# A hardware loop in place of straight-line code over the expert tiles of a mixture-of-experts stage

**Profiler page.** One profiled execution on the slowest core, in us unless ns is written; L12 is line 12 of the kernel. 1 busy time (PEld: TensorE's weight loads), 2 busy tenths in 40 slices (PEclk: granted clock), 3 DMA queues, 4 the chain that ended last, 5 costly groups with the idle time before them and its releaser, 6 DMA issues. The chain is left out here.

```text
span 1375.1 us, 36333 instructions
## 1 busy us (share of the span) xinstructions
PE 1097.5 (80%) x12786; PEld 729.3 (53%) x12966; DVE 1014.5 (74%) x1759; ACT 638.5 (46%) x1196; POOL 644.1 (47%) x464
## 2 busy tenths in 40 slices
PE   1557988989889889898898998999688615999961
PEld 0323555556556556556555655666477503666631
DVE  5727997999899799799799979999467522444424
ACT  3423654655555555555565555555365401333310
POOL 0053763683584385376368348434366462000152
PEclk9657999999999999999999999999889757999986
DMA  7024222321521512422232152130197022111223
GB/s 247 14 61 133 48 56 71 96 51 38 139 59 29 139 39 55 127 49 56 64 103 52 38 136 56 31 74 14 53 344 260 33 98 78 57 61 59 67 85 107
DMA packets 99048, 116.08 MB, mean 84 GB/s; under 512 B 45198, under 2 KB 79055, under 8 KB 98639
## 3 DMA queue, kind: packets, MB, share of 16 engines
q1 hardware_dynamic: 88270, 86.92, 23.4%
q10 hardware_dynamic: 7552, 18.51, 4.0%
q0 software_dynamic: 3072, 8.39, 2.0%
HBM read 43.61 MB, written 30.80 MB: 54 GB/s over the span
## 5 line engine op out<-in xcount | busy, mean ns | idle before, releaser
L802 DVE TENSOR_REDUCE part_max<-mx 128x1 f32<-128x427 f32 x768 | 420.3, 592 | 76.5 <-PE mx L582 74.9
L707 ACT ACTIVATE prob<-sc 128x512 f32<-128x512 f32 x640 | 348.2, 595 | 202.7 <-PE sc L570 199.3
L902 POOL TENSOR_TENSOR prob_lo<-prob 128x1024 bf16<-128x1024 f32 x128 | 249.1, 1946 | 291.9 <-ACT prob L707 291.9
L582 PE MATMUL mx<-K,Q 128*128 128x427 bf16 x768 | 240.3, 353 | 47.3 <-issue 19.1
L611 PE MATMUL pv<-VV,prob_lo 128*128 128x65 bf16 x2560 | 272.2, 196 | 0.0
L814 DVE TENSOR_TENSOR prob_lo<-prob 128x1024 bf16<-128x1024 f32 x192 | 267.1, 1391 | 6.6 <-ACT prob L707 6.6
L609 PE MATMUL pv<-VV,prob 128*128 128x65 bf16 x2560 | 271.0, 194 | 0.8 <-POOL prob_lo L902 0.6
L610 PE MATMUL pv<-VV,prob 128*128 128x64 bf16 x2560 | 271.0, 194 | 0.0
L609 PEld LDWEIGHTS pv<-VV,prob 128*128 128x128 bf16 x2560 | 241.9, 100 | 31.2 <-issue 1.1
L570 PE MATMUL sc<-Q,K 65*128 65x512 bf16 x640 | 246.8, 386 | 10.0 <-issue 4.0
L610 PEld LDWEIGHTS pv<-VV,prob 128*128 128x128 bf16 x2560 | 239.4, 98 | 25.5 <-issue 0.8
(11 more groups left out here) (186 smaller groups left out, 1855.8 us busy)
## 6 DMA issues: line engine op xcount, KB each, us to landing
we<-in_w_exp ACTq DMA_DIRECT2D x16, 768.0 KB, 6.2
q32s<-q SPq DMA_DIRECT2D x128, 64.0 KB, 2.0
Q<-next_q_hi SPq DMA_DIRECT2D x32, 256.0 KB, 3.6
attention_out<-o_out SPq DMA_DIRECT2D x64, 128.0 KB, 2.0
o_in<-attention_out SPq DMA_DIRECT2D x16, 512.0 KB, 6.0
expert_inputs<-zeros SPq DMA_DIRECT2D x7, 768.0 KB, 5.5
expert_outputs<-zeros SPq DMA_DIRECT2D x7, 768.0 KB, 7.4
VV<-next_v SPq DMA_DIRECT2D x16, 322.5 KB, 3.4
```

What stands on the lines that cost most here:

```text
L582: ins = pe.matmul(mx[:, bank, 0:pl.width], Q1[a][:, c * QC + qt * P:c * QC + (qt + 1) * P], K1[a][:, k0:k0 + pl.width], start=True, stop=True)
L707: act.activation(prob[:, s % PRING, j, :], sc[n % 2][:], ACT.Exp, scale=HD ** -0.5).then_inc(exp_done, 1)
L802: dve.tensor_reduce(part_max[:, b_ % 2, qt, h:h + 1], mx[:, pl.part_banks(qt, h)[0]:pl.part_banks(qt, h)[-1] + 1, 0:pl.width], mybir.AxisL ...
L902: pool.tensor_tensor(prob_lo[:, s % PRING, 0:g, :], prob[:, s % PRING, 0:g, :], hi_half(prob[:, s % PRING, 0:g, :])[:, :, 1::2], ALU.subtr ...
```

**Old kernel.**

- time, median of 3 runs: 1374.19 us (1372.84 to 1376.95)
- the profiled execution, its own time: 1376.95 us
- its span, mean granted clock: 1375.1 us, 0.916
- PE, PEld, DVE, ACT, POOL busy: 80%, 53%, 74%, 46%, 47%
- expert tiles, first transpose to last down matmul: about 1128 to 1360 us

**Computes.**

```python
x = x + xattn(layernorm(x), ctx_1024, ctx_1024, _lenS2, ...)      # 2048 tokens x 256, 16 heads, up to 1601 keys
x = x + ffn(layernorm(x), gate_w, w1, w2, w3)

def ffn(xf, gate_w, w1, w2, w3):                                   # 8 experts, d_ff 512, top 2
    probs = softmax(einsum('td,ed->te', xf, gate_w))
    weights, idx = top_k(probs, 2)
    weights = weights / sum(weights)
    x1 = silu(einsum('td,efd->tef', xf, w1))
    x3 = einsum('td,efd->tef', xf, w3)
    out_all = einsum('tef,edf->ted', x1 * x3, w2)
    return einsum('tkd,tk->td', take_along_axis(out_all, idx[:, :, None], axis=1), weights)
```

**Change tried.** The code for tiles 1 to 38, written out on each of PE, ACT, DVE and SP, becomes a loop of 5 turns of 6 tiles (`TURN` = 6, `TURNS` = (39 - 2) // 6 - 1 = 5), which covers tiles 1 to 30, followed by straight code for tiles 31 to 38. Inside the loop, `q` is a register, so the semaphore thresholds, the addresses of loads and stores and the index of the owner's number are computed from it at run time; `need` takes its second branch there. At the start of each turn TensorE loads two owners' numbers in place of carrying one over. GpSimd's program does not use `body` and is as before, and so are the data, the buffers and the order of operations on each engine.

```diff
@@ -1315,7 +1315,10 @@
         stored = sem("stored")
 
         def body(program, engine):
-            program(0, range(1, MT), True)
+
+            with engine.Fori(0, TURNS) as q:
+                program(q, range(1, TURN + 1), False)
+            program(TURNS, range(1, MT - TURNS * TURN), True)
 
         with nc.Block() as block:
             @block.sync
```

**Effect.** The kernel now needs 0.61% more time.

The loop takes 1383.44 us in the median (1380.78 to 1387.7, 5 runs) beside 1374.78 us for the kernel before (5 runs): a ratio of 1.0061, with a 95% interval of 1.0037 to 1.0086. The change costs 8.7 us.

What follows compares the result with a forecast made beforehand. TensorE was taken as the bound where the loop acts; 1374 + 12 for four jumps + 3 for thresholds - 6 back from holes gave 1383 us, 8 times in 10 between 1357 and 1400.

Steps and rivals of the forecast that it cites:

- TensorE bounds the stage: Expert loop: TensorE, busy 49.63 of 50 us at full granted clock, sets the time, so what matters is what stops it.
- Each backward jump costs 3.1 us: TensorE at the expert loop's four backward jumps: each turn's code fetched anew, nearly the attention loop's price, 12 us in all.
- 0.1 us per tile for thresholds from registers: Looped tiles: thresholds computed ahead of some ten waits per tile cost 0.1 us for each of 30 tiles, 3 us.
- The first hole: Chain's hole of 18.5 us ahead of the loop, while GpSimd's scatters or gathers run: it stays.
- The two late ones: Holes of 15.7 and 19.0 us in the tiles left straight: if from late code, one may shrink; 6 us back on average.
- The sum: Whole kernel: 1374 + 12 for jumps + 3 for thresholds - 6 from the holes = 1383 us.
- the credit of 6: Straight tiles after the loop: 6 us regained on average, as a shorter program might shrink one of two holes there.
- The strongest other side: Tail's code has arrived when gathers start, both holes there vanish, loaded jumps nearly free: 1374 + 10 - 34 = 1350 us.
- jumps within loaded code are nearly free: Expert loop's backward jumps: almost no cost once their code is loaded, a condition of the 1350 us case.
- That side's sum: Whole kernel if both holes in the straight tail vanish: 1374 + 10 - 34 = 1350 us.

**Why the forecast time was right and two of its terms were not.**

The main cause of the 8.7 us is TensorE's own instruction stream, which stops at the turns' boundaries and runs slower inside the turns. In the profiled executions it cost 5.1 us at four backward jumps, 2.6 us in 24 tiles within turns, and 0.8 us at the loop's exit. With the loop on TensorE alone and straight code on the three other engines, the kernel took 1.0062 times the time of before, the full loop 1.0061 times.

- **TensorE bounds the stage: right.** Before, it was busy 49.63 of 50 us at the full granted clock; any stop of it is lost. After, 366 matmuls fit where 390 did.

- **Each backward jump costs 3.1 us, because a turn of six tiles is fetched anew: wrong.** This is the step that failed. The price was taken from the attention loop, where five of its six jumps stop TensorE for 15.6 us. The expert loop's jump costs 1.27 us of a tile's time, so four cost 5.1 us and not 12. Code is not fetched again: TensorE's instruction queue moved 2 packets in 140 us where straight code drew 12, and none from 1180 to 1290 us, which holds all four jumps. With a body of twelve tiles it moved none in the whole second turn, at the same stop of 1.21 us. The Trainium skill, in "Runtime: NRT & Kernel Launch", section "Instruction fetch mechanics", says that a taken branch whose target lies outside the current window of two pages forces a fetch of the target's page first. The same section puts TensorE's instruction memory at 128 KiB, refilled in blocks of 16 KiB; the packets here agree with the block (0.20 MB in 12 packets). On the window the measurement decides: a jump back over twelve tiles, 12 / 2.6 = 4.6 packets of straight code, drew no fetch.

- **What set the attention loop's jump apart was in the trace of the kernel before.** Its jumps lie about 112 us apart, and in four turns of it, from 345.8 to 792.6 us, the same queue moved 52 packets, 13 a turn, where six expert tiles are 2.3 packets of straight code. In each of its six stops one packet moved:

```profile
q8 instruction: 52, 0.85, 0.8%
```

```profile
q8 instruction: 1, 0.02, 2.0%
```

The first line is those four turns, the second the stop from 453.9 to 456.9 us. So that loop does fetch its body anew in each turn, and the expert loop does not. How much of the 3.1 us is the fetch was not tried.

- **What the 1.27 us are instead.** Cutting the straight code into turns, with no loop, already puts 0.55 us on the tile at each turn's top: TensorE loads two owners' numbers there, one after the other, ahead of its first matmul, while everywhere else one load is hidden behind queued work. Five loops of a single turn each, so a loop's end and entry that no jump crosses backward, add 0.32 us. The remaining 0.4 us came with the jump that is taken and the register arithmetic of a turn's start, which were not separated; whether the 0.32 us is all in the jump's price is not shown either, as a loop that goes on has no entry there. Moving the second load behind the first six matmuls took the tiles across the jumps from 5.77 to 5.95 us down to 5.04 to 5.33 and the one after the exit from 5.39 to 4.67.

- **0.1 us per tile for thresholds from registers: right.** 24 tiles within turns take 4.68 us in place of 4.57, so 2.6 us where 3 was given. They are TensorE's, not the others': with the loop on TensorE alone they took 4.62 to 4.78 us. They come with the turn's number in a register: in loops of a single turn, where it is a constant, these tiles took 4.57 to 4.61 us.

- **The first hole stays: right. The two late ones give back 6 us on average: wrong.** All three stayed, 52.4 us in the chain against 53.2, and the two late ones alone were 35.1 us against 34.7. In the profiled executions the five steps with the two late holes took 1.4 us less in all.

- **The sum met the time by luck.** The forecast was 9 us more than before, the profiled executions differ by 7.6. The jumps cost 7 us less than forecast, and 4.6 us of the credit of 6 did not come. The exit, 0.8 us, had not been counted, nor had the later rise of the clock, 0.4 us. These errors nearly cancel, and that is why 1383 us met 1383.44. That the loop is slower at all is clear of the noise (1.0037 to 1.0086), if only by 0.6%.

- **The strongest other side, 1350 us by losing both late holes: did not happen, and not for want of the code.** With the loop made one turn longer on TensorE, ScalarE and VectorE, the tiles under the first gathers ran from code that had run five times, while no packet of code moved; the first late hole was still there, 10.9 + 8.0 us, and the kernel took 1389.13 us, 1.0113 times the time of before. The second, 18.8 us, fell on straight code there, and TensorE's instruction queue moved no packet in it. In the kernel before no packet of code moved in either late hole, so its trace already spoke against code that arrives late. The condition that jumps within loaded code are nearly free fell too, at 1.27 us. That side's sum also had 10 us for the loop without saying from what; nearly free jumps and the 3 us of thresholds make 3.

- **What the late holes follow is GpSimd's bursts; why they do is open.** In the kernels before and after and in the six variants, each late hole of the chain ends 3.3 to 3.9 us behind the start of the last of 16 indirect DMAs (after: 1327.55 and 1357.44 us, the holes end at 1331.19 and 1361.28), and a burst lasts about 20 us in all of them. VectorE and ScalarE wait there for semaphores behind matmuls that TensorE's records show as done up to 9 us earlier. Whether the signal is late, or the records are early, was not tried.

- **How far the tiles account for the totals.** For straight code cut into turns, loops of a single turn, the loop on TensorE alone and the full loop, the first 33 steps add 2.7, 4.1, 7.9 and 8.9 us, and the ratios of the times, 1.0024, 1.0031, 1.0062 and 1.0061, make 3.3, 4.3, 8.5 and 8.4 us. With the second load moved and with twelve tiles to a turn the steps add 4.3 and 5.3 us, but the ratios, 1.0055 and 1.0054, make some 7.5 us. For the twelve tiles 5.3 us still lies within the ratio's interval (from 1.0038), for the moved load 4.3 us lies just below it (from 1.0034). So no shorter total is shown for either, and those 2 to 3 us stay open.

**What to carry to other kernels.**

Price a loop by what stands at its turn's top on the engine that bounds it: register loads and the taken jump come in series ahead of the first instruction, and a load that is free in mid-stream cost half a microsecond there. Don't carry a jump's price from a loop with far longer code; look at the instruction queue's packets per turn to see whether a body is fetched again, and inside a hole before blaming it on code. A forecast that meets the time can still hold two wrong terms that cancel, which only the times of the single tiles bring out. Add up all the tiles to the last one: a long wait that falls across the edge of the sum can look like a gain or a loss.

**What was not expected of the hardware.**

- TensorE reran a body of twelve tiles, 4.6 packets of code long, with no packet on the instruction queue, at the same 1.2 us stop as a body of six.
- A loop that runs once and never jumps backward still cost 0.32 us per turn beyond the same straight code.
- Waits of 8 to 19 us for results of TensorE appear during each burst of indirect DMAs, end 3.3 to 3.9 us behind the start of the last DMA where it is a burst of gathers; the first late one did not go when the code's fetching was taken out.
